# Attention units moved to earlier slots beside a mixture-of-experts block

### What is the reference?

```python
x = x + _L0_attn_a_ref(_layernorm(x), ...)
x = x + _L0_ffn_ref(_layernorm(x), ...)
...
# _L0_ffn_ref: F = 896, E = 8 experts, R = 32, K = 2
base1, base3 = x @ W1.T, x @ W3.T
for k in range(K):
    lora1 = jnp.einsum('ter,efr->tf', mask[:, :, None] * a1[:, None, :], B1)
    lora3 = jnp.einsum('ter,efr->tf', mask[:, :, None] * a3[:, None, :], B3)
    x2 = jax.nn.silu(base1 + lora1) * (base3 + lora3)
    down = x2 @ W2.T
    ...
    out = out + (down + lora2) * rw[:, k:k + 1]
```

### What does the change do?

Inside the router block of sample c, the stages of the attention of sample d are moved to other slots, most of them half a block or a block earlier. No instruction is added or taken away. Unit 1 keeps its `weights` in "f1". The down projections and what stands beside them stay.

```diff
             experts(stage, 0, c, {"f1": [("weights", 0, (d, 1))],
-                                  2: [("values", 0, (d, 1)), ("scores", 0, (d, 2))],
-                                  "f3": [("values_t", 0, (d, 1))], 3: [("weights", 0, (d, 2))],
-                                  "f4": [("values", 0, (d, 2))], 4: [("scores", 0, (d, 3)),  ("values_t", 0, (d, 2))],
-                                  5: [("weights", 0, (d, 3))],
-                                  "f6": [("values", 0, (d, 3))], 6: [("values_t", 0, (d, 3))],
-                                  7: [("out_in", 0, d)], 8: [("out_proj", 0, d), ("norm_x", 1, d)],
+                                  "f2": [("values", 0, (d, 1)), ("scores", 0, (d, 2))],
+                                  2: [("values_t", 0, (d, 1))], "f3": [("weights", 0, (d, 2))],
+                                  3: [("values", 0, (d, 2)), ("scores", 0, (d, 3))],
+                                  "f4": [("values_t", 0, (d, 2))], 4: [("weights", 0, (d, 3))],
+                                  "f5": [("values", 0, (d, 3))], 5: [("values_t", 0, (d, 3))],
+                                  6: [("out_in", 0, d)], 7: [("out_proj", 0, d), ("norm_x", 1, d)],
                                   "down00": [("norm_t", 1, d), ("router", 0, d), ("top_exp", 0, d), ("gates", 0, d)],
                                   "down01": [("spread_t", 0, d)], "down10": [("spread", 0, d), ("spread2", 0, d)]})
```

### Where does the old version spend its time?

One profiled execution on the slowest core, in us unless ns is written; L12 is line 12 of the kernel. 1 busy time (PEld: TensorE's weight loads), 2 busy tenths in 40 slices (PEclk: granted clock), 3 DMA queues, 4 the chain that ended last, 5 costly groups with the idle time before them and its releaser, 6 DMA issues.

```text
span 1363.6 us, 17785 instructions
## 1 busy us (share of the span) xinstructions
PE 1223.9 (90%) x6928; PEld 928.1 (68%) x6928; DVE 742.8 (54%) x1712; ACT 420.4 (31%) x909; POOL 79.7 (6%) x69
## 2 busy tenths in 40 slices
PE   6889898998999999978787998989899999898887
PEld 5568465674876778857665865747568677787666
DVE  5554278597447547434634333977954564574451
ACT  3523021221332242433453521203123223423352
POOL 0000000000120220000000000000001101200000
PEclk9989989998999999999998999989899999999999
DMA  9100000000000000000000000000000000000000
GB/s 379 68 1 0 0 1 0 1 1 0 1 0 1 1 1 1 1 1 8 1 9 1 1 1 0 1 1 0 1 0 1 1 1 1 0 1 1 1 1 16
DMA packets 3411, 17.33 MB, mean 13 GB/s; under 512 B 257, under 2 KB 2305, under 8 KB 2817
## 3 DMA queue, kind: packets, MB, share of 16 engines
q1 hardware_dynamic: 2896, 14.12, 2.6%
q10 hardware_dynamic: 432, 2.08, 0.4%
HBM read 15.15 MB, written 1.05 MB: 12 GB/s over the span
## 4 chain that ended last, share of the span: by engine, by line
PE 57%; DVE 22%; issue 10%; ACT 7%; POOL 2%; DMA 0%; DVEq 0%; POOLq 0%; ACTq 0%
PE bank L652 53%; ACT scr L1244 3%; DVE scr L1737 3%; DVE scr L1736 2%; DVE scr L1754 2%; DVE scr L1753 2%; PE bank L669 2%; DVE XnT L1910 1%; DVE XnT L1912 1%; DVE scr L1679 1%; DVE scr L1514 1%; DVE stat L1506 1%; POOL rstd L2056 1%; DVE X L1499 1%; DVE negmax L1596 1%
## 5 line engine op out<-in xcount | busy, mean ns | idle before, releaser
L652 PE MATMUL bank<-pack,scr 128*128 128x512 f32 (+2 forms) x944 | 310.6, 481 | 10.5 <-ACT scr L1222 8.5
L652 PE MATMUL bank<-XnT,pack 128*128 128x256 f32 x1024 | 255.4, 390 | 11.8 <-ACT XnT L1222 7.3
L652 PEld LDWEIGHTS bank<-pack,scr 128*128 128x128 f32 x944 | 177.1, 192 | 118.1 <-issue 93.5
L652 PE MATMUL bank<-scr,pack 128*128 128x256 f32 x944 | 233.9, 389 | 18.9 <-DVE scr L1679 18.0
L652 PEld LDWEIGHTS bank<-XnT,pack 128*128 128x128 f32 x1024 | 194.6, 194 | 46.1 <-ACT XnT L1222 9.6
L652 PEld LDWEIGHTS bank<-scr,pack 128*128 128x128 f32 x944 | 182.2, 195 | 51.0 <-DVE scr L1679 21.3
L1244 ACT ACTIVATE scr<-bank,negmax 128x256 f32<-128x256 f32 (+1 forms) x256 | 82.7, 444 | 89.8 <-DVE negmax L1596 89.8
L1679 DVE TENSOR_TENSOR scr<-bank,scr 128x256 f32<-128x256 f32 x112 | 47.3, 424 | 114.1 <-ACT scr L1293 111.9
L1222 ACT ACTIVATE scr<-bank 128x512 f32<-128x512 f32 (+7 forms) x112 | 51.0, 473 | 185.9 <-PE bank L652 92.4
L1293 ACT ACTIVATE scr<-bank 128x256 f32<-128x256 f32 x112 | 42.0, 383 | 207.6 <-PE bank L652 146.7
L1594 DVE TENSOR_REDUCE negmax<-bank 128x2 f32<-128x512 f32 x64 | 43.8, 684 | 77.7 <-PE bank L652 77.7
(11 more groups left out here) (177 smaller groups left out, 1436.1 us busy)
## 6 DMA issues: line engine op xcount, KB each, us to landing
pack<-pack_dram SPq DMA_DIRECT2D x1, 6152.0 KB, 17.2
pack<-pack_dram SPq DMA_DIRECT2D x1, 2180.0 KB, 29.7
pack<-pack_dram SPq DMA_DIRECT2D x1, 1595.0 KB, 23.8
X<-x SPq DMA_DIRECT2D x4, 256.0 KB, 18.5
pack<-pack_dram SPq DMA_DIRECT2D x1, 1024.0 KB, 19.3
out_dram<-X SPq DMA_DIRECT2D x4, 256.0 KB, 2.1
pack<-pack_dram ACTq DMA_DIRECT2D x1, 975.5 KB, 7.1
pack<-pack_dram SPq DMA_DIRECT2D x1, 793.5 KB, 25.0
```

The lines of the kernel that those rows point to most:

```text
L652: return pe.matmul(o, l, r, start=start, stop=stop, skip_group_check=True)
```

### What were the times without the change?

| | before |
|---|---|
| median of 3 runs | 1365.41 us |
| lowest, highest | 1365.39, 1371.37 us |
| profiled execution, own time | 1365.39 us |
| its span | 1363.6 us |
| mean granted TensorE clock | 0.973 |
| TensorE matmul busy | 1223.9 us (90%) |
| VectorE busy | 742.8 us (54%) |
| ScalarE busy | 420.4 us (31%) |
| chain of work that ended last | PE 57%, DVE 22%, issue 10%, ACT 7% |

### What happened to the run time?

The kernel now needs 0.51% more time.

| | before | changed |
|---|---|---|
| median of 20 runs each | 1371.61 us | 1379.38 us |
| lowest, highest | 1365.39, 1374.27 us | 1372.35, 1382.38 us |
| ratio changed / before | | 1.0051, 95% interval 1.0039 to 1.0064 |
| span of the first trace | 1363.6 us | 1376.2 us |
| mean granted TensorE clock | 0.973 | 0.970 |

The kernel became slower by 0.51%: 0.0051 x 1371.6 is 7.0 us, with the interval 5.3 to 8.8 us; the two medians themselves differ by 7.8 us. Both kernels have two groups of times with a gap between them. Before: 3 runs at 1365.4 to 1365.5 us and 17 from 1370.9 us up (median of the 17: 1372.8). Changed: 2 runs at 1372.4 and 1372.9 us and 18 from 1377.6 us up (median of the 18: 1379.6). Low group against low group and high against high the change costs 7.2 and 6.8 us.

The account below looks back on a forecast made before the run. The prediction took TensorE as the bound and added two new waits and a clock loss, 3.9 + 1.7 + 0.7 = 6.3 us, to 1365.4, giving 1371.7 us, 8 in 10 between 1368.5 and 1375.

Parts of the forecast that it names:

- TensorE bounds this stretch: Between 750 and 800 us TensorE has no idle time; an earlier slot removes no instruction and frees nothing there.
- First new wait, at x_first 3: TensorE waits about 3.9 us at x_first 3, as x_second 0's SiLU stands behind unit 2's exponentials and a table load.
- Second new wait, at x_first 6: TensorE waits about 0.7 us at x_first 6, with only a values_t (0.2 us) between x_second 3 and it.
- The other moved pieces: Remaining moved attention stages keep as much TensorE work as their inputs need; no further cost counted.
- The clock behind the longer wait: After the wait at x_first 3 the granted clock falls, partly to 1.2 GHz, costing 1.7 us once more.
- The sum: Over the changed stretch, 3.9 + 1.7 + 0.7 = 6.3 us slower.
- The faster outcome: Sample 3's attention, a block sooner, ends the 3.9 us wait before 840 us: about 1362 us; chance of faster 0.04.
- The base: Whole-kernel time before the change, taken as 1365.4 us, to which the 6.3 us were added.
- The chances: For the whole kernel's time: faster 0.04, within half a per cent 0.55, slower 0.41.

### Why was the prediction right in its sum and wrong in its time?

The main cause of the slowdown is that the scores of attention unit 2 were put ahead of x_second 0, the second-choice matmuls of the first tile of the router block. ScalarE's exponentials for these scores, and the table load behind them, then delay the SiLU of x_second 0, whose product frees the PSUM bank that x_first 3 (the first-choice matmuls of the fourth tile) writes. TensorE waits 3.90 us and runs the next 5.25 us partly at 1.2 GHz, 1.79 us more than the same work took at 2.4 GHz. That is 5.69 of the 6.64 us by which the changed stretch grew. With only ScalarE's order put back (exponentials behind that SiLU) the wait was 0.71 us, the clock stayed full, the stretch was 4.57 us shorter, and the loss against before fell from 0.51% to 0.17%. With the scores of unit 2 behind x_second 0 on all engines it was 0.26%.

- **TensorE bounds this stretch, and the move frees nothing there: right.** From 750 to 800 us it was busy all 50 us before; no wait inside or behind the block became shorter. The three that stand in the trace behind the moved stages (0.69, 0.90, 3.90 us) are the same to 0.01 us after.
- **First new wait, at x_first 3, forecast 3.9 us: right.** Measured 3.90. It came out of two rows of the kernel before: 5.8 us from the end of the scores to the first product behind them, less about 2.0 us of TensorE work. Those two figures give 3.8, so the last 0.1 us of the agreement is rounding. The Trainium skill says in "PSUM — Partial Sum Buffer", section "Engine vs sequencer instructions", that ScalarE's queue is strictly first in, first out. The trace agrees: the SiLU had its input at 769.9 us and ran at 773.11, directly behind the table load.
- **Second new wait, at x_first 6, forecast 0.7 us: right.** It follows from only a values_t standing between x_second 3 and x_first 6. Measured 0.71, in both traces of the changed kernel and with the exponentials or the whole scores of unit 2 put behind x_second 0.
- **The other moved pieces, forecast to cost nothing: right to 0.2 us.** TensorE's idle time in the stretch grew by 4.62 us, which the two waits make up. Its busy time grew by 2.02 us, of which x_first 3 holds 1.79. The other 0.2 us were not placed in full; the four matmuls right behind the wait at x_first 6 are shown 0.1 us longer than the same ones without a wait.
- **The clock behind the longer wait, forecast 1.7 us: right in size, with some luck.** x_first 3 took 1.79 us more than x_first 4. The forecast carried over what one wait of that size had been followed by. Such a wait does not cost the same each time: behind the 3.90 us wait after the block, the way to the next matmuls on the layer norm took from 8.06 to 9.29 us in the six traces.
- **The sum, forecast 6.3 us: right.** The stretch grew by 6.64 us in both pairs of traces, and the run times give 7.0 (5.3 to 8.8).
- **The faster outcome, held unlikely, in which the earlier attention would end a 3.9 us wait before 840 us: it did not come.** That wait hangs on the normalisation of the other sample and is 3.90 us before and after.
- **The base: this step failed.** The prediction added 6.3 us to 1365.4 us and bounded the time at 1375. But 1365.4 was the median of three runs of which two fell into the rare low group. Of 20 runs of the kernel before only 3 are there, and the median is 1371.6; of 19 taken later only 1 is. From the base of 1371.6 the same sum gives 1377.9 us, against 1379.4 measured. The remaining one of those first three runs, 1371.37 us, showed the spread of 6 us, and the range left no room for it.
- **The chances: leaned to within half a per cent.** The base 6.2 us too low had nothing to do with that: 6.3 of 1365.4 us is 0.46%, and the measured ratio is 0.51% with an interval across the bound. The small extra beyond the sum decides the side, and it is inside the uncertainty of the measurement.

What sets the two groups of times is only partly known. The one trace of the low group (1365.39 us) had full clock from 730 to 740 us and a low one from 715 to 725 (0.78 and 0.88). The other five traces (a second one of the kernel before, two of the changed kernel, one with the exponentials of unit 2 late and one with its scores late) had 1.00 from 715 to 725 and between 0.50 and 0.77 from 730 to 740. That cost them 5.1 us more on the way to x_first 1 and saved them 1.1 us ahead of it. Elsewhere ahead of that place they ran up to 3.7 us ahead of the low trace and up to 5.6 us behind it, also with the same instructions. With one trace of the low group, that the fall at 730 us divides the groups stays open.

### What carries over to other kernels?

Where all engines walk one list of stages, moving a stage moves it in every queue: before putting a block with a long ScalarE part (here 2.60 us of exponentials and a 1.28 us table load) ahead of a short step that frees a buffer, compare the time until that buffer is free with the TensorE work left in between. Filling earlier slots gains nothing where TensorE has no idle time. Take the base of a forecast from enough runs: a spread of 6 us in three runs is as large as the effect, while the length of the changed stretch in two traces repeated to 0.01 us.

### What was not expected of the hardware?

The same instructions with the same waits were granted different clocks in different executions. In the kernel before, behind the same wait of 2.35 us, the stretch from 735 to 740 us ran at 1.00 in one trace and 0.50 in the other, and the way from the norm_x to x_first 1 took 20.2 or 25.3 us. The execution spared there had its low clock (0.78 and 0.88) earlier, from 715 to 725 us, behind waits of 1.04, 0.49 and 0.81 us that the other one passed at 1.00. The Trainium skill's page "ScalarE: Activation LUTs", section "What ACT_TABLE_LOAD costs", puts a switch of tables at about 1.28 us for the load and 1.38 us more for a drain. The load is 1.28 us in these traces too, but the further 1.38 us do not appear: the exponentials end at 771.80 us, the load starts at 771.81, and the SiLU starts at 773.11, 1.3 us in all. For this kernel the measured 1.3 us counts.
